# Three borders of a four-layer kernel: the last spectra moved from SBUF to SBUF, image loads in a new order, the last pairs' inverse in a new order

### Which function is being tuned?

```python
# layer 0: 3-D spectral convolution on zero-padded axes (2*64-1 each)
X = jnp.fft.rfftn(x, s=(127, 127, 127), axes=(0, 1, 2), norm='ortho')
oc1 = jnp.einsum('dhwi,iodhw->dhwo', X[:16, :16, :16, :], w1)    # and the three other corners
y = jnp.fft.irfftn(out_ft, s=(127, 127, 127), axes=(0, 1, 2), norm='ortho')[:64, :64, :64]
# layer 1: cubic spline of 8 bases per channel
y = jnp.einsum('...ck,ck->...c', _spline_bases(x, grid, 3), W)
# layer 2: sign(x) convolved 3x3 with the sum of sign(W), plus bias
y = lax.conv_general_dilated(sign(x), sign(W).sum(0), (1, 1), 'SAME') + b.sum(0)
# layer 3: 2-D spectral multiplication of the lowest 32 x 32 modes
xf = jnp.fft.rfft2(x, axes=(1, 2))
y = jnp.fft.irfft2(pad(jnp.einsum('bxyc,xycd->bxyd', xf[:, :32, :32, :], W)), s=(64, 64), axes=(1, 2))
```

### Which lines change?

It has these parts.

- The spectra of the last two pairs no longer go to DRAM. SyncE (first half of the frequencies) and ScalarE (second half) each move them from `Z` straight into the rows of `modes`, eight moves per pair. `Z`, the DRAM buffer and `modes` get a new order of axes, so that the two channel halves lie beside each other, and the depth stage copies each slice in two halves. The weight pieces that stood before and behind the last reading back are issued at the end of the forward stage and the start of the depth stage.
- The stores of the last images, and the loads of the first pair's two images, are shared by SyncE and ScalarE.
- The load of the third pair (`load(2)`) is issued ahead of the copies of the first one, and its first inverse (`back0(2)`) stands ahead of the loop of splines in TensorE's program.
- The normalisation's statistics take each half of an image as soon as it is there.
- In the last inverse, the products of pair 2 over width stand ahead of those of pair 3 over height, VectorE makes one of pair 2's two copies, and the first pair's store is issued by ScalarE.

```diff
-    ZBUFS = 4
+    ZBUFS, MOVED = 4, 2
...
+    def row_of(self, image, ri):
+
+        quarter, at = divmod(image, D // 4)
+        return 4 * (ri * D // 4 + at) + quarter
+
+    def all_in(self, eng):
+
+        eng.wait_ge(self.modes_in, 16 * self.read)
+        eng.wait_ge(self.moved, 16 * 8 * self.MOVED)
...
-        Z = [pl.sb(f"z{p}", [128, PAIR, 2, KHP, G // 2]) for p in range(ZBUFS)]
+        Z = [pl.sb(f"z{p}", [128, PAIR, KHP, 2, G // 2]) for p in range(ZBUFS)]
...
                 for ri in range(2):
                     lo = sign * 64 + ri * 32
-                    dst = spectra_dram[quarter, ri, at * PAIR:(at + 1) * PAIR, :, :, sign * 128:sign * 128 + 128]
-                    eng.dma_start(dst.rearrange("d a k f -> k (d a) f"),
-                                  Z[p][lo:lo + 32, :, :, sign:sign + M].rearrange("k d a h g -> k (d a) (h g)")
+                    dst = spectra_dram[quarter, ri, at * PAIR:(at + 1) * PAIR, :, sign]
+                    eng.dma_start(dst.rearrange("d k f -> k d f"),
+                                  Z[p][lo:lo + 32, :, sign:sign + M].rearrange("k d h a g -> k d (h a g)")
                                   ).then_inc(z_out[p], 16)
+
+        def move(eng, n, sign):
+
+            eng.wait_ge(s_z, 2 * (n + 1))
+            for ri in range(2):
+                lo = sign * 64 + ri * 32
+                for d2 in range(PAIR):
+                    row = l0.row_of(n * PAIR + d2, ri)
+                    dst = l0.modes[row:row + 1, :].rearrange("o (k f) -> o k f", k=32)
+                    eng.dma_start(dst[:, :, sign * 256:sign * 256 + 256],
+                                  Z[n % ZBUFS][lo:lo + 32, d2, sign:sign + M].rearrange("k h a g -> k (h a g)")
+                                  ).then_inc(l0.moved, 16)
 
...
-                if s == NP + 1:
-                    for e in s_xn.values():
-                        sp.wait_ge(e, NP)
-                    l0.load_piece(sp, l0.RING, 0)
-                if s >= 3:
-                    store(sp, s - 3, (0, 1) if s - 3 < NP - 1 else (0,))
+                if 3 <= s < NP + 3 - l0.MOVED:
+                    store(sp, s - 3, (0, 1))
+                if s >= NP + 3 - l0.MOVED:
+                    move(sp, s - 3, 0)
                 if s in PIECE_AT:
                     l0.load_piece(sp, *PIECE_AT[s])
                 if s in READ_AT:
                     lo, hi, cut = READ_AT[s]
                     l0.read_back(sp, spectra_dram, lo, hi, cut, 4)
-                if s == NP:
+                if s in (NP, NP + 1):
+                    lo, hi = {NP: (NP - 8, NP - 4), NP + 1: (NP - 4, NP - l0.MOVED)}[s]
                     for ri in range(2):
                         for k in (0, KW // 2):
-                            l0.read_few(sp, spectra_dram, NP - 8, NP - 4, ri, k, k + KW // 2, l0.modes_in)
-                            l0.read += 1
-                if s == NP + 1:
-                    for ri in range(2):
-                        for k in (0, KW // 2):
-                            l0.read_few(sp, spectra_dram, NP - 4, NP - 2, ri, k, k + KW // 2, l0.modes_in)
-                            l0.read += 1
-                    l0.load_piece(sp, l0.RING, 1)
+                            l0.read_few(sp, spectra_dram, lo, hi, ri, k, k + KW // 2)
+            for e in s_xn.values():
+                sp.wait_ge(e, NP)
+            for piece in range(l0.PIECES):
+                l0.load_piece(sp, l0.RING, piece)
...
-            store(act, NP - 1, (1,))
+            for n in range(NP - l0.MOVED, NP):
+                move(act, n, 1)
...
-                    dve.tensor_tensor(Z[p][:, :, half].rearrange("p d h g -> p g d h"),
+                    dve.tensor_tensor(Z[p][:, :, :, half].rearrange("p d h g -> p g d h"),
...
-        spectra = l0.modes[:].rearrange("p (a k h g) -> p k a h g", k=KW, a=4, g=8)
+        spectra = l0.modes[:].rearrange("p (c k h a g) -> p k c h a g", c=2, k=KW, a=2, g=8)
+        spread = T[:].rearrange("p h (a c g) -> p c h a g", a=2, c=2)
...
+        def store_images(eng, g, groups):
+
+            eng.wait_ge(s_y, 8 * g + 8)
+            for kg in groups:
+                eng.dma_start(dst[g, kg], Y[g % 2][kg * 32:kg * 32 + 2 * OWN].rearrange("p h k w o -> p h k (w o)")
+                              ).then_inc(y_out[g % 2], 16)
 
...
-            l0.read_few(sp, spectra_dram, NP - 2, NP, 0, 0, 2, l0.first_in)
-            l0.read_few(sp, spectra_dram, NP - 2, NP, 0, 2, KW, l0.rest_in)
-            for half, piece in ((l0.RING, 2), (l0.RING, 3), *((l0.RING + 1, n) for n in range(l0.PIECES))):
-                l0.load_piece(sp, half, piece)
+            for piece in range(l0.PIECES):
+                l0.load_piece(sp, l0.RING + 1, piece)
...
+            store_images(sp, TILES // 8 - 1, range(2, 4))
 
         @block.gpsimd
         def _(pool):
             pool.memset(SZ[1][:], 0.0).then_inc(s_zero[1], 1)
-            pool.wait_ge(l0.modes_in, 16 * READS)
-            pool.wait_ge(l0.first_in, 32)
+            l0.all_in(pool)
             for kw in range(1, KW):
-                if kw == 2:
-                    pool.wait_ge(l0.rest_in, 32)
-
                 pool.wait_ge(s_f, kw)
-                pool.tensor_copy(T[:].rearrange("p h (a g) -> p a h g", a=4), spectra[:, kw]).then_inc(s_turned, 1)
+                for c in range(2):
+                    pool.tensor_copy(spread[:, c], spectra[:, kw, c]).then_inc(s_turned, 1)
                 if kw == 4:
                     pool.wait_ge(s_mm, l0.FIRST)
...
-                    act.wait_ge(s_y, t + 1)
-                    for kg in range(4):
-                        act.dma_start(dst[g, kg], Y[p][kg * 32:kg * 32 + 2 * OWN].rearrange("p h k w o -> p h k (w o)")
-                                      ).then_inc(y_out[p], 16)
-
-            l0.read_few(act, spectra_dram, NP - 2, NP, 1, 0, 2, l0.first_in)
-            l0.read_few(act, spectra_dram, NP - 2, NP, 1, 2, KW, l0.rest_in)
+                    store_images(act, t // 8, range(4) if t < TILES - 1 else range(2))
+
             operands(act, copy, 0, 0)
...
-            dve.wait_ge(l0.modes_in, 16 * READS)
-            dve.wait_ge(l0.first_in, 32)
-            dve.tensor_copy(T[:].rearrange("p h (a g) -> p a h g", a=4), spectra[:, 0]).then_inc(s_turned, 1)
+            l0.all_in(dve)
+            for c in range(2):
+                dve.tensor_copy(spread[:, c], spectra[:, 0, c]).then_inc(s_turned, 1)
...
+        def load_images(eng, i, images):
+
+            for d2 in images:
+                eng.dma_start(IM[i % 2][d2 * 64:d2 * 64 + 64], images_dram[i * PAIR + d2].rearrange("r k f -> (r k) f")
+                              ).then_inc(im_in[i % 2], 16)
+
...
+        def rows3_part(i, b2, d2):
+
+            return AI3[i % 2][:, 8 * b2:8 * b2 + 8].rearrange("q g (h d) -> q (g h) d", d=PAIR)[:, :, d2]
+
+        def rows3_kept(eng, i, b2):
+
+            done = 4 * i + 2 * b2 + 2
+            if i > PART_PAIRS:
+                done -= 2
+            elif i == PART_PAIRS:
+                done = 4 * i + b2 + 1
+                eng.wait_ge(s_ai3_dve, b2 + 1)
+            eng.wait_ge(s_ai3, done)
+
+        def store_out(eng, i):
+
+            eng.wait_ge(s_y3, 4 * i + 4)
+            eng.dma_start(outv[i], Y3[i]).then_inc(y3_out, 16)
+
...
+                load_images(sp, i, (0,) if i == 0 else (0, 1))
...
             load(0)
             load(1)
+            load(2)
             sp.wait_ge(s_tn, 2)
             for b in range(4):
                 copies(sp, 0, 0, 6 if b == 0 else ON_SP, b * 512, 512, first_in[b])
-            load(2)
             replicate(1, 0)
             load(3)
             replicate(1, 1)
...
-            for i in range(OP):
-                sp.wait_ge(s_y3, 4 * i + 4)
-                sp.dma_start(outv[i], Y3[i]).then_inc(y3_out, 16)
+            for i in range(1, OP):
+                store_out(sp, i)
             sp.wait_ge(y3_out, 16 * OP)
...
+                    for d2 in range(1 if i == PART_PAIRS else PAIR):
+                        act.activation(rows3_part(i, b2, d2), H3[b2][d2][:, :], ACT.Copy).then_inc(s_ai3, 1)
+
+            load_images(act, 0, (1,))
             rows_back(0)
...
-            keep_mixed(1, (0, 1, 2, 3))
+            keep_mixed(1, (0, 1))
+            store_out(act, 0)
+            keep_mixed(1, (2, 3))
...
-                for b in range(4):
-                    k, before, use = bank_of("turn", i, b)
-                    dve.wait_ge(free[k], before + 1)
                 xi = XT[i % 3].rearrange("q (w h d) -> q d w h", h=H, d=PAIR)
-                for d2 in range(PAIR):
-                    for half in range(2):
+                for half in range(2):
+                    for b in (2 * half, 2 * half + 1):
+                        k, before, use = bank_of("turn", i, b)
+                        dve.wait_ge(free[k], before + 1)
+                    for d2 in range(PAIR):
```

(67 more changed lines are left out.)

### Where does the old version spend its time?

The page is one execution under the profiler, slowest core; times in us unless marked ns, Lnnn a source line. Parts: engine busy times, 40 slices in busy tenths (PEclk is TensorE's granted clock), DMA queues, the critical chain, the costliest instruction groups (busy, mean ns, idle before and its releaser), DMA issues. The chain is left out here.

```text
span 931.5 us, 19050 instructions; the slowest of 8 cores (919.5 to 931.5 us)
## 1 busy us (share of the span) xinstructions
PE 679.7 (73%) x7562; PEld 469.2 (50%) x7562; DVE 588.6 (63%) x1610; ACT 346.4 (37%) x641; POOL 178.6 (19%) x161
## 2 busy tenths in 40 slices
PE   3999999973783465655666665547389999999776
PEld 3999999962451233333333333325134534456666
DVE  5899999942983446656564567415298787852413
ACT  3688887741211110111111111002276757561221
POOL 2455555521010000000000000003232213310000
PEclk9999999995986677777777768768699999998998
DMA  8689999996979999999999999742534525452525
GB/s 273 222 280 279 331 316 316 309 288 180 339 272 318 351 330 340 338 342 336 343 342 339 337 329 349 271 124 76 163 106 134 137 69 137 126 175 49 136 71 205
DMA packets 65671, 227.68 MB, mean 244 GB/s; under 512 B 18624, under 2 KB 45248, under 8 KB 51664
## 3 DMA queue, kind: packets, MB, share of 16 engines
q1 hardware_dynamic: 57784, 216.90, 72.0%
q0 software_dynamic: 2464, 6.23, 2.3%
q10 hardware_dynamic: 5336, 3.34, 1.4%
HBM read 191.40 MB, written 17.83 MB: 225 GB/s over the span
## 5 line engine op out<-in xcount | busy, mean ns | idle before, releaser
L680 PE MATMUL B_pm<-L_w,B_sz 128*32 128x256 f32 x1984 | 175.0, 515 | 139.7 <-DMA L_w<-in_L_conv_w 134.0
L680 PEld LDWEIGHTS B_pm<-L_w,B_sz 128*32 128x32 f32 x1984 | 78.9, 140 | 218.0 <-issue 109.0
L631 DVE TENSOR_TENSOR B_cross<-B_pm,L_diag 128x1024 f32<-128x1024 f32 x64 | 78.4, 1225 | 142.4 <-PE B_pm L680 141.3
L488 PE MATMUL A_ph<-A_fh,L_once 128*128 128x68 f32 x1024 | 128.9, 281 | 0.0
L488 PEld LDWEIGHTS A_ph<-A_fh,L_once 128*128 128x128 f32 x1024 | 126.7, 198 | 2.6
L595 ACT ACTIVATE B_sz<-B_pd 32x256 f32<-32x256 f32 x128 | 47.9, 374 | 209.7 <-PE B_pd L661 207.0
L636 DVE TENSOR_REDUCE B_r<-B_cross 128x128 f32<-128x1024 f32 x64 | 78.1, 1220 | 2.2
L587 POOL COPY B_t<-L_modes 128x1024 f32<-128x1024 f32 x15 | 15.6, 1040 | 318.6 <-PE B_pd L661 318.6
L499 PE MATMUL A_pz<-A_rows,A_fw 128*128 128x272 f32 x256 | 67.5, 407 | 0.5 <-ACT A_rows L355 0.5
L1266 ACT ACTIVATE C_square<-C_wk,K_shut 128x2048 f32<-128x2048 f32 x32 | 63.0, 1994 | 6.9 <-DVE C_wk L1414 6.9
L1642 PE MATMUL C_pu<-C_square,K_cb 128*32 128x512 f32 x384 | 54.6, 638 | 13.9 <-DVE C_ub L1427 9.3
(11 more groups left out here) (179 smaller groups left out, 1026.4 us busy)
## 6 DMA issues: line engine op xcount, KB each, us to landing
L_w<-in_L_conv_w SPq DMA_DIRECT2D x57, 2048.0 KB, 27.9
L_once<-in_x SPq DMA_DIRECT2D x14, 1024.0 KB, 10.2
L_w<-in_x SPq DMA_DIRECT2D x12, 1024.0 KB, 11.6
L_w<-in_L_conv_w SPq DMA_DIRECT2D x20, 512.0 KB, 8.5
spectra<-A_z SPq DMA_DIRECT2D x126, 64.0 KB, 6.7
A_x<-in_x SPq DMA_DIRECT2D x6, 1024.0 KB, 11.6
L_modes<-spectra SPq DMA_DIRECT2D x12, 512.0 KB
C_copies<-C_xt SPq DMA_DIRECT2D x40, 128.0 KB, 4.0
```

The source lines that it names most:

```text
L488: ins = pe.matmul(P_h[b][:, (g - lo) * width:(g - lo + 1) * width], XN[n % 2][:, g * 128:g * 128 + 128], fh[:, :], start=True, stop=True)
L631: dve.tensor_tensor(cross[:], P_m[half][:, :].rearrange("p (n b) -> p n b", b=8), l0.diag[:].unsqueeze(1).broadcast_to([128, 128, 8]), ALU ...
L680: ins = pe.matmul(P_m[half][kg * 32:kg * 32 + 32, at:at + 256], SZ[kw % 2][:, 2 * half + k2, hh * 4 + kg, 2 * s:2 * s + 2] .rearrange("p r ...
```

### How fast was the old version?

| what | value |
|---|---|
| measured, median of 3 | 931.77 us |
| profiled execution, its own time | 933.25 us |
| span of its slowest core | 931.5 us |
| forward stage, about | 0 to 209 us |
| depth stage, about | 210 to 618 us |
| images stage, about | 618 to 931.5 us |
| TensorE busy, of the span | 679.7 us, 73% |
| VectorE busy | 588.6 us, 63% |
| last stores of spectra, two by ScalarE | issued from 205.74, 0.84 us |
| last stores of spectra, two by SyncE | issued from 208.31, 1.05 us |
| first memset of VectorE in the depth stage | from 210.27, 1.76 us |
| 234 to 612 us: transfer engines busy, rate | 95%, 324 GB/s |
| 657 to 671 us: TensorE busy, of 14 us | 0.76 us |
| 700 to 760 us: TensorE busy, of 60 us | 57.08 us |
| copies `C_copies<-C_xt`, median to landing | 4.0 us |
| four stores of the last images, ScalarE's queue | issued from 613.61, 2.53 us |

### Faster or slower?

New time over old: 0.9817, so faster.

The change made the kernel faster by 1.8%: 913.75 us against 931.24 us, medians of 8 runs each (911.21 to 916.54, and 928.37 to 933.16). The ratio is 0.9817, with a 95% interval of 0.9797 to 0.9837, so 17.5 us were gained where 25.3 us had been forecast.

What follows compares the result with a forecast made beforehand. The prediction took the depth stage as bound by its weight stream, with waits at both its borders to be shortened. It summed 8.5 + 1.5 + 1 + 14 + 0.5 = 25.5 us gained, giving 906.5 us, range 899 to 916.

Steps and rivals of the forecast that it cites:

- the wait of 13.3 us: Second border, ahead of the spline: TensorE stands from 657.7 to 670.97 until the third image's load; 13.3 us to be saved.
- a slow clock and late copies: Second border: 1.5 us deducted from 13.3 + 2.2 us, leaving a gain of 14 us.
- The first border: Last spectra to depth stage: with direct moves the first copy starts about 213 instead of 221.83, 8.5 us gained.
- the landing: End of the direct moves: 4.4 us, as the reads needed, after issues ending near 208, so 212.
- The small terms: Last image stores and first image loads split, 1.5 us; statistics from half an image, 1 us; last pairs' inverse reordered, 0.5 us.
- The last inverse: Last pairs' inverse, nearly a solid TensorE and VectorE stretch: the new order gives 0.5 us.

### Why the direction was right and the size was not

**The main cause.** The kernel went from 931.2 to 913.8 us, where 906.5 had been forecast, and the gain is the third image's load. In the kernel before, SyncE issued 36 copies, 0.65 us each, ahead of that load, and TensorE, which works in order, stood at the image's first inverse for 13.24 us with squares of the second tile already waiting behind it. With the load issued ahead of the copies and the inverse ahead of the splines, and nothing else changed, the kernel took 913.8 us (0.9831 of before, against 0.9817 for the whole change); with the whole change but this, it took 930.9 us (1.0003).

The forecast had this step right and 14 us for it: the wait of 13.3 us and the inverse of 2.2, less 1.5 for a slow clock and late copies. Between VectorE's first and fourth clamp (a clamp is its operation on one set of copies in the spline), the stretch with the wait in it, it measured 16.9 us (26.0 to 9.1 us between the medians of the cores). The copies were not late: they had landed when the clamps came. The clock worked both ways. Right behind its wait TensorE ran at a granted clock of 0.56, near the lower of its two levels (1.2 and 2.4 GHz), and a group of eight sums took 1.93 us; in the changed kernel, without the wait, core 0 made such a group in 1.07 us at a clock of 1.00. But on three of the eight cores the clock of this stretch was 0.82 or 0.83 and the stretch 1.3 to 1.5 us longer, and behind it, up to the last clamp, cores took from 150.7 to 153.8 us where all eight had taken 150.8 or 150.9 before. So from the first to the last clamp a core took 176.8 us before and 160.7 after (medians), 16.0 us less, but only 13.4 us less on the slowest core (177.0 to 163.6). The forecast's 14 us lies between the two.

**The first border: the step that failed.** The forecast let the direct moves of the last spectra be issued by 208 and land at 212, and the first copy of the depth stage run at 213, 8.5 us early (8.8 by its own instants). It ran 1.8 us early (medians 222.1 and 220.3), and since two executions of this same program part differ by 2 us there, 0.4 to 1.3 us, counted from the last spectra, is the better figure. On the slowest core the last move was issued 3.4 us after the last spectra, where 2.3 had been allowed, since an issue took 0.61 us and not 0.42 to 0.53. Above all the landing, taken as the 4.4 us of the reads that the moves replace, was 9.7 us behind the last issue (206.76 to 216.44). Two things were overlooked. The copy also waits for the reads of the two pairs before, 28 and 29, which are four rows each and issued at the same time; before the change they landed at 215.7 on the slowest core, and after it at 215.4, for all that they were issued 3.5 us earlier, and the last parts of the moves landed behind them. And pieces of the depth stage's weights, 512 KB each, are now issued right behind the moves. With the pieces held back until the spectra were in, the first copy came 3.7 us earlier (2.9 from the last spectra), so crowding is part of it; but even then the last spectra trickled in until 214 on core 0 with a share of 0.14 to 0.28 of the transfer engines, never more than four packets of 16 KB at a time, 0.61 us each. So four of the sixteen engines carried these reads at the end, and the last parts of the moves ran between and behind their packets. With those reads given to a single engine, by a transfer of one row each, they landed one after the other, on core 0 until 235, and the kernel took 931.8 us. That four rows went to four engines, and that the number of engines decides, is thus shown. How much a better cut would bring stays open: moving these pairs directly as well ran into SyncE's issues instead (913.1 us), and the same reads spread over more engines were not measured.

The Trainium skill, "DMA: Bandwidth & Descriptors", section "Why a DMA increments its semaphore by 16 and not by 1", says that a transfer from a hardware queue runs on the largest number of engines up to 16 that divides the slowest dimension on both sides, and on the lowest-numbered ones. By that rule, four rows go to four engines and a row that has become one piece goes to one, and all such transfers share the same engines. The trace agrees: four packets at a time for the four rows, and one at a time, at a share of 0.08, for eight transfers of one row each; it does not tell the engines' numbers.

That 913.8 us lies inside the forecast's range of 899 to 916 does not speak for this step. At least 6.7 of its 8.5 us did not come, and the 2.9 us more than forecast between the first and the fourth clamp hid a part of that.

**The first copy does not carry the stage with it.** The forecast said that whatever brings the first product forward brings the whole depth stage forward. Late copies did move it: 16.3 us later at the copy was 16.4 us later at the last product, and 7.4 us later was 8.2 us. Early ones did not: 3.7 us and 2.8 us earlier at the copy gave last products 0.9 and 1.1 us later. In both early cases the weight pieces were issued later, from 216.2 and 213.4 in place of 206.9 on the slowest cores. The stage ends some 2 us after its last weights have come through, so what counts is the idle time of the transfer engines, wherever it lies: on core 0, with the pieces early they idled at 222 to 226 (share 0.21), with the pieces held at 210 to 216 (0.27 to 0.00). Over the whole stretch from the last spectra to the last weights their idle time, by the packets, was 15.1 us (median of the cores) in the changed kernel, 18.0 with the pieces held, 23.4 with the last pairs through DRAM and 33.8 with the single-row reads, and the stretch took 392.8, 394.1, 401.2 and 408.3 us. Before the change it was 14.3 us idle in 392.9 us: the change itself did not make the engines idle less, and the products waited no less for weights (125.0 us before and 127.3 after, medians). The two go together, though not one for one.

**The moves against what they replaced.** The forecast compared them with a reading back that ended at 221.83. That end was only of the first two of sixteen slices, which the old code read ahead of the rest. With the last pairs' reads taken whole, the first copy came at 227.7 and the kernel took 920.0 us. So the moves are worth 6 us against whole reads, and next to nothing against the two-slice trick.

**The small terms.** Sharing the last stores and first loads, and statistics from half an image, were given 2.5 us and measured 1.8 us between the last product and the first copies (medians 34.3 and 32.5 us). The last inverse was given 0.5 us and gave nothing: from the issue of its last load to the end the median core took 24.5 us before and after. None of these shows in the measured time when the load is put back.

### What carries over to other kernels?

Look first for an engine that works in order and waits for a transfer queued behind a long run of issues: the chain of waits shows it as a row of issues, and moving one load ahead of them can be worth more than removing a round trip. Before a transfer is replaced to bring a stage forward, list everything that the stage's first instruction waits for, with the landing of each, and ask how many transfer engines carry each of them. A stage that is bound by a stream ends earlier only if the stream's engines idle less, so count their idle time and not the first product. And compare medians of the cores: the slowest core before and the slowest core after can be different cores, and a row of their pages then shows that difference and not the change.

### What did the runs show that was not expected?

- A transfer of a 64 KB row, written as 16 parts that lie one behind the other, became one packet of 65,536 bytes on one engine: 2.4 to 4.7 us each, at 33 GB/s, where other engines were free.
- In the changed kernel, packets of 16 KB took 0.6 us in a steady stream and 1.2 us from 210 to 214 on core 0 and the slowest core, just after the weight pieces were started; a share of the transfer engines near 1 stood for 193 to 290 GB/s then, and for 389 to 410 GB/s a few microseconds later.
- Packets of 1 KB between two places in SBUF took mostly 0.05 to 0.1 us each on either queue, even with 32 of them ending in one partition. It was not the packets themselves that made the moves late.
